# An adaptive layer-norm block with attention and a token-made feed-forward: first stage reordered by need, gate guard and residual base moved to the last pair, the adapter's token rows laid on all partitions by DMA

## The chip, the cores and the metric

The kernel runs on the 8 cores of one Trainium2 chip. Each core takes one batch row; they exchange nothing. The metric is the device time of the slowest core, in microseconds (us).

## What is computed

```python
mod = (silu(c) @ wmod).reshape(8, 6, 1, -1)          # c [8, 256], wmod [256, 1536]
sa, ca, ga, sb, cb, gb = (mod[:, j] for j in range(6))
ga, gb = (sign(g) * max(|g|, 0.25) for g in (ga, gb))       # sign(0) = 1; "the guard"
h = layernorm(x) * (1 + ca) + sa                             # x [8, 1024, 256]
# attention: 16 heads of 64 over 1024 tokens, rope on q and k
n = layernorm(h) * ln_scale + ln_bias
q, k, v = (n @ down_q.T) @ up_q.T, (n @ down_kv.T) @ up_k.T, (n @ down_kv.T) @ up_v.T
x = x + ga * (softmax(rope(q) @ rope(k).T / 8) @ v @ w_out.T + h)
h = layernorm(x) * (1 + cb) + sb
even, odd = h[:, 1:17][:, ::2], h[:, 1:17][:, 1::2]          # 16 tokens of h
m1 = (even[:, :4, :, None] * odd[:, :4, None, :]).reshape(-1, 1024, 256)
m2 = (even[:, 4:, :, None] * odd[:, 4:, None, :]).reshape(-1, 256, 1024)
x = x + gb * (gelu(h @ (W1 + scale * m1).T + b1) @ (W2 + scale * m2).T + b2)
```

## The kernel before

Everything is fp32; most products on TensorE (PE) are made of three passes over high and low parts. ScalarE (ACT) writes the high part, VectorE (DVE) or GpSimd (POOL) the low one. Each engine runs a program written out by hand. PSUM has two chains of banks: T banks, which ACT empties, and M banks, which DVE empties (the trace names an M bank M, R or O by its place in PSUM). The whole order of both chains is fixed at build time from the tables below.

**First stage.** SP loads x in two halves, small constants, `wd`, pair weights, `wv`, `cos_sin`; ACT's queue loads `wm`, the weights of `mod`, in 512 KB (`wm_first_in`: sa, ca) and 1024 KB (`wm_rest_in`). PE runs idle products that feed nothing (`keep_clock`, L647), then the rows sa, ca (L469), the columns sb, cb (L659) and the rows ga, gb (L469). DVE makes layer-norm statistics (L1097 to L1111), the modulated `hbuf`, and again statistics of `hbuf`; POOL the reciprocal root (L998) and the splits of weights (L1013, L1015). ACT writes `nbuf`. PE transposes it (`turn_h`, L477), multiplies by `wd` (`down`, L485) into `c_h` and `c_l`, and makes q and k of head pair 0 (`first_proj`, L495). DVE forms the guard of ga, gb (L1349 to L1355) and half 0 of the residual base `xres = hbuf * ga + x` (L1362, L1367); POOL makes half 1 (L1031, L1034). V is made in 16 units of three products (L524): four ahead of the first maxima, eight between them, two after, two in step 0. Row maxima of the scores (L541 on PE, L1202 on DVE) go over PE (L548), ACT (L857) and a DMA into `mrows`; only then can scores of the pair start.

**Steps 0 to 7**, one head pair each. PE makes scores (L731) less the maxima (L744), ACT takes the exponential `Pt` (L928), PE multiplies by V (L776), POOL adds `Pt` into `acc` (L1075) for the sums. Tables `FIRST`, `STEP` and `LAST` give slots to what lies between: maxima of this and the next pair, rope of the next, `invert` (L1213; DMAs to `inverse_sums` and back into `rb`) and `normalise` (L1218) of the pair before. The weights W1, W2 of the feed-forward (8 loads of 256 KB into `w_sb`) are loaded in steps 1 to 4.

**Last pair.** Half 0's sums come as columns (L566, L1223), are spread by PE (L577), half 0 is normalised (L1229) and projected by `wo` (`out_proj`, L589; quarter 0). DVE adds the residual (L1237, L1239), then the second layer norm of the quarter; PE turns it (L600), ACT writes it as `h3T`, `h_h` (L833).

**Tail.** `TAIL_PE`, `TAIL_DVE`, `TAIL_ACT` are the orders from here. DVE writes scaled odd tokens (L1252) and the even tokens on a diagonal, `D_sb` (L1255); four products with ones (`lora`, L608) spread them over all partitions in M banks, and L1277 adds their outer products to `w_sb`. ACT and DVE split the weights (L956, L1288). Quarters 1 to 3 follow through `out`, norm, `turn`, `ffn1` and `ffn2` (L615), gelu on ACT (L969, L973).

Of the kernel before, what the change touches and what calls it, by code (L numbers as in the profile page):

```python
# [50 lines left out]
V_EARLY, V_LATE, V_RATE = 4, 14, 100  # L51
# [18 lines left out]
def product(slot, n):  # L70
# [27 lines left out]
BEFORE_MOD, BEFORE_H, BEFORE_C = 14, 24, 4  # L98
# [14 lines left out]
W_PIECES = {p: [(2 * p - 2, 9), (2 * p - 1, 11)] for p in range(1, 5)}  # L113
# [29 lines left out]
def m_unit(p, what, n):  # L143
# [25 lines left out]
def m_order():  # L169
    units = [("mod", 0, 0), ("mod", 0, 1), ("mod", 0, 2)]  # L170
# [26 lines left out]
def t_order():  # L197
# [3 lines left out]
    units += [(what, 0, 3) for what in ("proj", "swap")]  # L201
# [24 lines left out]
NORMS = [("x", 0), ("x", 1), ("h", 0), ("h", 1)] + [("x1", q) for q in range(QUARTERS)]  # L226
NORM_TILES = HALVES + HALVES + [range(q * TPQ, (q + 1) * TPQ) for q in range(QUARTERS)]
# [7 lines left out]
def build(nc, x, w_pair, w_swap, w_v, w_down, w_out, w1, w2, ln_cols, b1_cols, b2, lora_scale,  # L235
# [7 lines left out]
    with ctx:
# [129 lines left out]
        def _(sp):  # L373

            for half in range(NHALF):
# [1113 lines left out]
```

## Time and profile before

| | us |
|---|---|
| median of 3 runs (the runs) | 492.07 (486.77, 492.07, 492.41) |
| the profiled execution | 487.56 |
| its span, core 2 | 485.8 |
| spans of the cores | 474.6 to 485.8 |

All rows are of one profiled execution and of its slowest core, core 2, unless a core is named. Times count from the span's first instruction; 487.56 - 485.8 = 1.76 us lie outside it. Busy shares of the span: PE 95%, DVE 71%, POOL 69%, ACT 47%. In timeline rows the columns are start, duration of the group, engine, line, operation, output<-inputs, count, and in brackets the idle time before with what ended it.

### The profile page before, as it was taken

What the parts mean: (1) busy time and instruction counts of PE and PEld (TensorE: products, weight loads), DVE (VectorE), ACT (ScalarE), POOL (GpSimd) and SP (SyncE); (2) the same over time, 40 slices, a digit from 0 to 9 for tenths busy, and PEclk for the clock granted to TensorE, in tenths of its full rate; (3) what the DMA queues carried; (4) which work ended last, traced back from release to release, by engine and by line L of the source; (5) the groups of instructions that cost most, each with busy time, mean ns of one, the idle gap of its engine ahead of it and who ended that gap; (6) DMA issues with size and microseconds to landing.
All of it is one profiled execution on the core that took longest, in us unless ns stands there. A gap on an engine that the chain in (4) does not pass through costs nothing.

```text
span 485.8 us, 7703 instructions; the slowest of 8 cores (474.6 to 485.8 us)
## 1 busy us (share of the span) xinstructions
PE 460.1 (95%) x2764; PEld 279.4 (58%) x2764; DVE 344.7 (71%) x533; ACT 226.2 (47%) x445; POOL 335.4 (69%) x273
## 2 busy tenths in 40 slices
PE   4896999889999999999999999999999998999997
PEld 4574654445545455454554545545544574989997
DVE  2678869697789788878878978888753125676442
ACT  1252544444553645436454364543563323755560
POOL 2148608859889989998998998998899919202100
PEclk8599999999999999999999999999999899999999
DMA  7700030000130121111012011011004000000001
GB/s 196 220 2 0 0 110 0 2 1 2 45 81 20 44 58 41 46 47 55 11 36 87 12 46 46 0 45 47 1 2 132 2 1 0 1 2 10 13 23 43
DMA packets 13317, 18.57 MB, mean 38 GB/s; under 512 B 5728, under 2 KB 9312, under 8 KB 13024
## 3 DMA queue, kind: packets, MB, share of 16 engines
q1 hardware_dynamic: 12432, 16.45, 11.1%
q10 hardware_dynamic: 848, 1.64, 1.1%
q8 instruction: 22, 0.36, 0.3%
q14 instruction: 15, 0.12, 0.1%
HBM read 12.66 MB, written 1.11 MB: 28 GB/s over the span
## 4 chain that ended last, share of the span: by engine, by line
PE 80%; DVE 9%; DMA 4%; issue 3%; ACT 2%; ACTq 0%; DVEq 0%
PE O L776 20%; PE T L731 16%; PE M L541 9%; PE T L744 5%; PE R L495 5%; PE M L615 4%; DVE mxp L1202 4%; PE T L615 4%; PE M L589 4%; DMA VS<-in_w_mod 3%; PE T L524 2%; PE T L556 1%; PE R L589 1%; PE O L647 1%; DVE q_low L1194 1%
## 5 line engine op out<-in xcount | busy, mean ns | idle before, releaser
L1075 POOL TENSOR_TENSOR acc<-acc,Pt 128x512 f32<-128x512 f32 x192 | 249.9, 1322 | 23.9 <-ACT Pt L928 12.7
L928 ACT ACTIVATE Pt<-T 128x512 f32<-128x512 f32 x256 | 135.6, 605 | 151.2 <-PE T L744 151.1
L1202 DVE TENSOR_REDUCE mxp<-M 128x2 f32<-128x1024 f32 x120 | 146.9, 1224 | 50.6 <-PE M L541 47.2
L776 PE MATMUL O<-Pt,Vp 128*64 128x512 f32 x512 | 126.1, 611 | 0.0
L776 PEld LDWEIGHTS O<-Pt,Vp 128*64 128x64 f32 x512 | 31.3, 137 | 61.3 <-issue 40.7
L541 PE MATMUL M<-k_high,q_high 64*128 64x512 f32 x251 | 59.3, 453 | 5.5 <-DVE mxp L1202 4.9
L541 PEld LDWEIGHTS M<-k_high,q_high 64*128 64x128 f32 x251 | 24.5, 183 | 63.2 <-DVE mxp L1202 31.9
L1075 POOL TENSOR_TENSOR acc<-Pt 128x512 f32<-128x512 f32 x32 | 40.5, 1287 | 18.6 <-ACT Pt L928 18.6
L998 POOL TENSOR_TENSOR rstd<-ve,neg_half 128x4 f32<-128x4 f32 (+1 forms) x8 | 9.2, 1147 | 62.7 <-DVE ve L1111 62.7
L731 PE MATMUL T<-q_high,k_high 64*128 64x512 f32 x256 | 51.6, 398 | 0.2 <-ACT VS L816 0.2
L731 PE MATMUL T<-q_high,k_low 64*128 64x512 f32 x256 | 50.5, 390 | 0.0
L731 PE MATMUL T<-q_low,k_high 64*128 64x512 f32 x256 | 50.4, 390 | 0.0
L744 PE MATMUL T<-mrows,spread 64*128 64x512 f32 x256 | 47.9, 389 | 1.2 <-DMA mrows<-top 1.2
L731 PEld LDWEIGHTS T<-q_high,k_high 64*128 64x128 f32 x256 | 24.1, 185 | 8.2 <-ACT Pt L928 2.0
L744 PEld LDWEIGHTS T<-mrows,spread 64*128 64x128 f32 x256 | 24.0, 184 | 6.8 <-DMA mrows<-top 1.6
L731 PEld LDWEIGHTS T<-q_high,k_low 64*128 64x128 f32 x256 | 24.2, 184 | 5.5
L731 PEld LDWEIGHTS T<-q_low,k_high 64*128 64x128 f32 x256 | 24.2, 184 | 5.2
L969 ACT ACTIVATE hid<-T,b_t 128x256 f32<-128x256 f32 x32 | 13.3, 465 | 20.4 <-PE T L615 20.4
L589 PE MATMUL M<-wo,VS 128*128 128x256 f32 x96 | 21.6, 381 | 0.0
L1178 DVE TENSOR_TENSOR swapped<-R,cos_sin 128x512 f32<-128x512 f32 x28 | 19.1, 681 | 3.4 <-PE R L495 3.4
L589 PEld LDWEIGHTS M<-wo,VS 128*128 128x128 f32 x96 | 18.1, 190 | 5.2 <-issue 2.9
L1181 DVE STREAM_SHUFFLE swapped<-swapped 128x512 f32<-128x512 f32 x28 | 20.7, 740 | 0.0
(197 smaller groups left out, 696.7 us busy)
## 6 DMA issues: line engine op xcount, KB each, us to landing
Vp<-VS SPq DMA_DIRECT2D x8, 512.0 KB, 2.9
rb<-inverse_sums SPq DMA_DIRECT2D x14, 256.0 KB, 3.9
w_sb<-in_w SPq DMA_DIRECT2D x8, 256.0 KB, 3.1
xt<-in_x SPq DMA_DIRECT2D x2, 512.0 KB, 8.6
VS<-in_w_mod ACTq DMA_DIRECT2D x1, 1024.0 KB, 15.9
wp<-in_w_pair SPq DMA_DIRECT2D x8, 128.0 KB, 3.1
cos_sin<-in_rope SPq DMA_DIRECT2D x1, 1024.0 KB, 13.8
wo<-in_w_out SPq DMA_DIRECT2D x1, 1024.0 KB, 4.9
```

The source lines that it names most:

```text
L495: mm = pe.matmul(bank[:, :], weights(w, kind), (c_h, c_l)[m][:, kind, cols], start=(i == 0), stop=(i == len(PASSES) - 1))
L541: pe.matmul(bank[:, :], q_high[p % 2][head(h), t * P:(t + 1) * P], k_high[p % 2][head(h), half * HALF:(half + 1) * HALF], start=True, stop ...
L589: mm = pe.matmul(bank[:, t * D:(t + 1) * D], VS[:, f, (TPQ * q + t) * P:(TPQ * q + t + 1) * P], wo[:, f, :], start=(f == 0), stop=(f == NP ...
L615: mm = pe.matmul(bank[:, cols], of(weights[w], k), of(moving[m], k), start=(k == 0 and i == 0), stop=(k == n - 1 and i == len(PASSES) - 1))
L731: pe.matmul(banks[h][:, :], keys[head(h), kk], queries[head(h), q], start=(n == 0), stop=False)
L744: pe.matmul(TB[T_AT["score", p, 2 * i + h] % T_RING][:, :], spread[head(h), :], mrows[head(h), q], start=False, stop=True).then_inc(t_read ...
L776: mm = pe.matmul(OB[DH * h:DH * h + DH, :], Vp[u][:, k, DH * h:DH * h + DH], Pt[:, (2 * i + h) % P_RING, :], start=(k == 0), stop=(k == NT ...
L928: act.activation(Pt[:, j % P_RING, :], bank[:, :], ACT.Exp, scale=SCALE).then_inc(t_used, 1)
L1075: added = pool.tensor_tensor(sl, Pt[:, (j - 2 + h) % P_RING, :] if k == 1 else sl, Pt[:, (j + h) % P_RING, :], ALU.add)
L1178: dve.tensor_tensor(part, RB[:, :], cos_sin[:, 1, cols], ALU.mult).then_inc(stage_done, 1)
L1181: dve.stream_shuffle(part, part, NEIGHBOURS).then_inc(stage_done, 1)
L1202: dve.tensor_reduce(mxp[:, part, at:NT:TPH, m % 2], MM[:, :, :], AX.X, ALU.max).then_inc(m_used, 2)
```

## The change

1. **First stage.** SP issues every load, in this order: x half 0, `wm` for sa and ca, x half 1, `ident`, `ln_t`, `wd`, `wp0`, `ws`, `cos_sin`, `wv`, `wp1`, the rest of `wm`, the late constants. DVE takes half 0 of x through `hbuf` before it looks at half 1. PE turns each tile of `nbuf` as it comes. The columns sb, cb and rows ga, gb follow `first_proj(3)`, in T banks. `keep_clock` runs 22, 32, 3, 8 and 3 products (14, 24, 4 before; the trace counts each twice). No unit of V stands ahead of the maxima, four (two before) behind their rows, four (two) in step 0.
2. **Guard and residual base** leave the first stage and stand in `LAST` on DVE: five operations on 128x512 for both gates, one 128x256 row, two of 128x1024 for each half.
3. **W loads**: all eight in the last step, when both halves of the base are made.
4. **Adapter.** `D_sb` and the four products with ones are gone. PE transposes 8 even tokens back (`back`), ACT copies them, SP writes them to DRAM and reads them as two 512 KB loads broadcast to all partitions (`laid`); L1308 in after.py reads that. Tail orders change.

```diff
-V_EARLY, V_LATE, V_RATE = 4, 14, 100
+V_EARLY, V_LATE, V_RATE = 0, 12, 100
...
-LAST = A[0] + A[1] + A[2] + SUM + A[3] + A[4] + dve_item("invert") + A[5] + ROWS2 + \
-       [(None, "normalise", 0), (21, "column", 0), (22, "inverse", 0), (23, "out", 0),
-        (None, "norm", 0), (31, "turn", 0), (None, "spread", 0)]
...
+A = maxima_items("max2", EARLY, (1, 3, 5, 7, 9, 10.5))
+LAST = A[0] + A[1] + A[2] + SUM + A[3] + A[4] + A[5] + [(12, "rows2", 1)] + dve_item("invert") + dve_item("guard") + \
+    dve_item("base", 0) + dve_item("normalise") + [(21, "column", 0), (22, "inverse", 0)] + dve_item("base", 1) + \
+    [(23, "out", 0), (None, "norm", 0), (31, "turn", 0), (None, "spread", 0)]
...
-W_PIECES = {p: [(2 * p - 2, 9), (2 * p - 1, 11)] for p in range(1, 5)}
+W_PIECES = range(8)
...
-NORMS = [("x", 0), ("x", 1), ("h", 0), ("h", 1)] + [("x1", q) for q in range(QUARTERS)]
+NORMS = [("x", 0), ("h", 0), ("x", 1), ("h", 1)] + [("x1", q) for q in range(QUARTERS)]
...
+                if p == NP - 1:
+                    sp.wait_ge(base_done, NHALF)
+                    for n in W_PIECES:
                         load_w(n)
+                    sp.wait_ge(t_used, T_AT["back", 0, 0] + 1)
+                    sp.dma_start(odd_d, rb[0:2 * LORA, 0:D]).then_inc(odd_out, 16)
+                    sp.wait_ge(odd_out, 16)
+                    for second in range(2):
+                        rows = slice(LORA * second, LORA * (second + 1))
+                        sp.dma_start(laid[:, rows, :].rearrange("p r d -> p (r d)"),
+                                     odd_d[rows, :].rearrange("(a r) d -> a (r d)", a=1).partition_broadcast(P))\
+                            .then_inc(laid_in[second], 16)
...
+            def base(half):
+
+                tiles = slice(TPH * half, TPH * (half + 1))
+                dve.tensor_tensor(xres[:, tiles, :], hbuf[:, tiles, :], row(2, TPH), ALU.mult).then_inc(gated_h, 1)
+                dve.wait_ge(gated_h, half + 1)
+                dve.tensor_tensor(xres[:, tiles, :], xres[:, tiles, :], xt[:, tiles, :], ALU.add).then_inc(base_done, 1)
...
+                dve.wait_ge(laid_in[second], 16)
                 for a in range(TPL):
                     i = TPL * part + a
-                    even = bank[:, a * D:(a + 1) * D]
+                    even = laid[:, TPL * n + a, :]
```

The order of three places, first before, then after the change. PE's program from its start (O, M, R and T are banks of PSUM; VS holds `wm` there), before:

```order
L647 MATMUL O<-ones 128x128 x14
L469 MATMUL M<-VS,silu_bc 128x512 x2
L659 MATMUL M<-silu_c,VS 128x1 x8
L469 MATMUL R<-VS,silu_bc 128x256 x4
L647 MATMUL O<-ones 128x128 x24
L477 MATMUL T<-ident,nbuf 128x128 x8
L647 MATMUL O<-ones 128x128 x4
L485 MATMUL M<-hT,wd 128x512 x4
L477 MATMUL T<-ident,nbuf 128x128 x8
```
and after:
```order
L663 MATMUL O<-ones 128x128 x22
L482 MATMUL M<-VS,silu_bc 128x512 x2
L663 MATMUL O<-ones 128x128 x32
L491 MATMUL T<-ident,nbuf 128x128 x8
L663 MATMUL O<-ones 128x128 x3
L500 MATMUL M<-hT,wd 128x512 x2
L500 MATMUL R<-hT,wd 128x512 x2
L663 MATMUL O<-ones 128x128 x8
L510 MATMUL M<-c_h,wp_h 128x512
...
L510 MATMUL T<-c_h,w_swap_l 128x512
L689 MATMUL T<-silu_c,VS 128x1 x8
L482 MATMUL T<-VS,silu_bc 128x256 x4
```

The columns and the rows ga, gb left the start of the program and stand behind the last product of pair 0; the first turn now follows the first row alone.

DVE in the last pair, from its last maximum to quarter 0's residual, before:

```order
L1213 RECIPROCAL rc<-cs 128x16
L1202 TENSOR_REDUCE mxp<-M 128x2
L1209 TENSOR_REDUCE mx<-mxp 128x8
L1218 TENSOR_TENSOR VS<-VS,rb 128x1024
L1223 RECIPROCAL columns<-R 128x8
L1229 TENSOR_TENSOR VS<-VS,M 128x512
L1237 TENSOR_TENSOR M<-M,mod_rows 128x512
L1239 TENSOR_TENSOR xres<-M,xres 128x512
```
and after:
```order
L1226 RECIPROCAL rc<-cs 128x16
L1260 TENSOR_SCALAR guard<-mod_rows 128x512
L1261 TENSOR_SCALAR guard<-mod_rows 128x512
L1263 TENSOR_TENSOR guard<-guard,mod_rows 128x512
L1264 TENSOR_SCALAR guard<-guard 128x512
L1266 SCALAR_TENSOR_TENSOR mod_rows<-guard 128x512
L1270 TENSOR_TENSOR mod_rows<-mod_rows,b_bc 128x256
L1275 TENSOR_TENSOR xres<-hbuf,mod_rows 128x1024
L1277 TENSOR_TENSOR xres<-xres,xt 128x1024
L1231 TENSOR_TENSOR VS<-VS,rb 128x1024
L1236 RECIPROCAL columns<-M 128x8
L1242 TENSOR_TENSOR VS<-VS,M 128x512
```

In these rows L1231 is `normalise` and L1242 half 0's own. Eight operations came between `rc` and `normalise`; behind the last row shown stand L1275 and L1277 again, for half 1, ahead of the residual.

DVE in the tail, from the odd tokens on, before:

```order
L1252 TENSOR_SCALAR sodd<-h3T,ls_bc 128x16
L1255 TENSOR_TENSOR D_sb<-ident,h3T 128x8x128 x2
L1293 TENSOR_TENSOR h_l<-h3T,h_h 128x512
L1277 SCALAR_TENSOR_TENSOR w_sb<-R,sodd,w_sb 128x256 x4
L1277 SCALAR_TENSOR_TENSOR w_sb<-M,sodd,w_sb 128x256 x4
L1288 TENSOR_TENSOR w_l<-w_sb,w_h 128x2x512
L1237 TENSOR_TENSOR M<-M,mod_rows 128x512
L1239 TENSOR_TENSOR xres<-M,xres 128x512
```
and after:
```order
L1289 TENSOR_SCALAR sodd<-h3T,ls_bc 128x16
L1324 TENSOR_TENSOR h_l<-h3T,h_h 128x512
L1250 TENSOR_TENSOR M<-M,mod_rows 128x512
L1253 TENSOR_TENSOR xres<-M,xres 128x512
L1236 RECIPROCAL columns<-M 128x8
L1308 SCALAR_TENSOR_TENSOR w_sb<-laid,sodd,w_sb 128x256 x4
L1242 TENSOR_TENSOR VS<-VS,R 128x512
```

`D_sb` is gone, and quarter 1's residual and the columns stand ahead of the first sum of token rows.

## Rows read from the trace of the kernel before

**Rows 1.** Page: granted TensorE clock in 40 slices, tenths.
```profile
PEclk8599999999999999999999999999999899999999
```
**Rows 2.** Cores: span and granted clock of the fastest.
```profile
core 6: 474.6 us, clock 0.986
```
**Rows 3.** Windows of core 2: length, busy PE, PEld, DVE, ACT, POOL, clock.
```profile
68.80:109.00 40.20, 35.99 (x207) 18.56 (x208) 32.73 (x46) 19.36 (x38) 26.89 (x23) 1.00 0.00 1
109.00:149.50 40.50, 40.50 (x252) 20.77 (x250) 32.81 (x43) 20.64 (x43) 37.23 (x32) 1.00 0.15 44
```
**Rows 4.** Timeline, PE's start of core 2, then of cores 3 and 5.
```profile
13.99 3.75 PE L469 MATMUL M<-VS,silu_bc 128*128 128x512 f32 x4 [7.41 <-DMA VS<-in_w_mod]
17.82 3.57 PE L659 MATMUL M<-silu_c,VS 128*128 128x1 f32 x16
...
9.94 3.75 PE L469 MATMUL M<-VS,silu_bc 128*128 128x512 f32 x4 [3.27 <-DMA VS<-in_w_mod]
...
17.05 1.84 PE L659 MATMUL M<-silu_c,VS 128*128 128x1 f32 x16
```
**Rows 5.** Timeline, DVE of the residual base; PE behind it.
```profile
37.96 3.37 DVE L1362 TENSOR_TENSOR xres<-hbuf,mod_rows 128x1024 f32<-128x1024 f32 x1
...
46.48 0.67 PE L495 MATMUL M<-c_h,wp_h 128*128 128x512 f32 x1 [2.51 <-DVE c_l L1148]
```
**Rows 6.** Chain of core 2, four units of V ahead of the maxima.
```profile
52.46 2.74 PE T L524 x12
```
**Rows 7.** Core 6: first maximum and the row's transpose.
```profile
46.44 0.50 PE L541 MATMUL M<-k_high,q_high 64*128 64x512 f32 x1
57.94 0.27 PE L548 MATMUL T<-ident,mx 128*8 128x128 f32 x1 [0.76 <-ACT VS L816]
```
**Rows 8.** Timeline, last pair of core 2.
```profile
363.76 16.79 POOL L1075 TENSOR_TENSOR acc<-acc,Pt 128x512 f32<-128x512 f32 x12
370.52 0.25 DVE L1213 RECIPROCAL rc<-cs 128x16 f32<-128x16 f32 x1 [1.04 <-DMA cs<-sums]
377.91 1.49 DVE L1218 TENSOR_TENSOR VS<-VS,rb 128x1024 f32<-128x1024 f32 x1 [5.86 <-DMA rb<-inverse_sums]
384.00 1.54 PE L577 MATMUL M<-ident,columns 128*64 128x128 f32 x16 [0.39 <-DVE columns L1223]
```
**Rows 9.** Timeline, tail: DVE beside POOL's additions.
```profile
406.04 1.30 DVE L1252 TENSOR_SCALAR sodd<-h3T,ls_bc 128x16 f32<-128x16 f32 x1 [6.14 <-ACT h_h L833]
407.26 3.42 DVE L1255 TENSOR_TENSOR D_sb<-ident,h3T 128x1024 f32<-128x1024 f32 x2
410.60 1.75 DVE L1293 TENSOR_TENSOR h_l<-h3T,h_h 128x512 fp32r<-128x512 f32 x1
403.40 8.39 POOL L1075 TENSOR_TENSOR acc<-acc,Pt 128x512 f32<-128x512 f32 x5
```
**Rows 10.** Line L1218 in all steps: ns, least, median, most.
```profile
L1218 DVE TENSOR_TENSOR VS<-VS,rb x7: 1333/1348/1593, 150.3 to 377.9; 128x1024 f32<-128x1024 f32 x7
```
**Rows 11.** Timeline, tail: PE.
```profile
410.83 1.10 PE L608 MATMUL R<-D_sb,ones 128*128 128x512 f32 x2 [1.27 <-DVE D_sb L1255]
427.18 7.07 PE L589 MATMUL M<-wo,VS 128*128 128x256 f32 x32
```
**Rows 12.** Chain, tail: ffn1(0), ffn2(0), out(3); ACT: last of turn(1).
```profile
417.91 6.10 PE T L615 x48
440.82 5.75 PE M L615 x48
446.57 6.91 PE R L589 x32
...
427.43 0.57 ACT L833 ACTIVATE h_h<-T,mod_t 128x256 fp32r<-128x256 f32 x1
```
**Rows 13.** DMA issues: KB each, us to landing.
```profile
rb<-inverse_sums SPq DMA_DIRECT2D x14, 256.0 KB, 3.9
```

More of the change, by code:

```diff
@@ L163 @@
-TAIL_ACT = [("w_high", 0), ("w_high", 1), ("gelu", 0), ("norm", 1), ("gelu", 1), ("turn", 1), ("w_high", 2), ("w_high", 3),
-            ("gelu", 2), ("norm", 2), ("gelu", 3), ("turn", 2), ("gelu", 4), ("norm", 3), ("gelu", 5), ("turn", 3),
-            ("gelu", 6), ("gelu", 7)]
+TAIL_PE = [("back", 0), ("out part", 0), ("out part", 1), ("column", 1), ("inverse", 1), ("out", 2), ("ffn1", 0), ("turn", 1),
+           ("ffn1", 1), ("turn", 2), ("ffn2", 0), ("out", 3), ("ffn1", 2), ("turn", 3), ("ffn2", 1), ("ffn1", 3), ("ffn2", 2),
+           ("ffn2", 3), ("ffn2", 4)]
@@ L208, in t_order @@
     for what, q in TAIL_PE:
-        units += [("turn", 0, q)] if what == "turn" else \
+        units += [(what, 0, q)] if what in ("turn", "back") else \
             [("ffn1", q, bank) for bank in range(NH // 2)] if what == "ffn1" else []
@@ L373, in _, with load_x @@
         def _(sp):
[L375 removed]
+            def load_x(half):
                 sp.dma_start(xt[:, half * TPH:(half + 1) * TPH, :],
@@ L602, in turn, with back @@
                 mm.then_inc(t_ready, 1)
-            def lora(n):
-                bank = m_bank("lora", NP - 1, n)
-                pe.wait_ge(spread_done, KD)
-                pe.matmul(bank[:, :], ones[:, :], D_sb[:, TPL * n:TPL * (n + 1), :, :],
-                          start=True, stop=True).then_inc(m_ready, 1)
+            def back():
+                bank = t_bank("back", 0, 0)
+                pe.wait_ge(t_used, T_AT["turn", 0, 0] + 1)
+                for k in range(KD):
+                    mm = pe.transpose(bank[0:2 * LORA, k * P:(k + 1) * P], h3T[:, k, 1:1 + 4 * LORA:2], ident[:, :])
+                mm.then_inc(t_ready, 1)
             def split_product(bank, weights, moving, cols, n, of):
@@ L654, in _ @@
             mod_row(m_bank("mod", 0, 0), slice(0, 2 * D), 0).then_inc(m_ready, 1)
+            keep_clock(BEFORE_H)
+            pe.wait_ge(low_in, 16 * LOW)
+            turn_h(0)
+            keep_clock(BEFORE_DOWN)
+            for kind in (1, 0):
+                down(kind, 0)
+            keep_clock(BEFORE_C)
+            first_proj(0)
+            turn_h(1)
+            keep_clock(BEFORE_DOWN1)
+            for kind in (1, 0):
+                down(kind, 1)
+            for n in range(1, 4):
+                first_proj(n)
             pe.wait_ge(wm_rest_in, 16)
-            bank = m_bank("mod", 0, 1)
+            bank = t_bank("mod", 0, 1)
             for j in range(2 * KD):
@@ L795, in _ @@
                     turn(n)
-                elif what == "lora":
-                    lora(n)
+                elif what == "back":
+                    back()
                 elif what == "ffn1":
@@ L1393, in _ @@
                         spread_tokens()
+                    elif what == "guard":
+                        guard_gates()
+                    elif what == "base":
+                        base(n)
                     elif what == "max2":
```

225 lines of the change are left out of this document (100 added, 125 removed).

## The prediction

> **What bounds the kernel now.** I read the cores first: they span 474.6 to 485.8 us, core 6 [rows 2] being the fastest, so 11 us lie between cores that run the same program. Then the slices of the granted clock [rows 1]: it is full but for the second slice (half: 1.2 of 2.4 GHz), its neighbours and one dip in the last pair, so PE is slowed only near the start. The windows come next [rows 3]: an inner step (109 to 149.5 us) has PE busy for all of its 40.5 us, step 0 for 35.99 of 40.2 us. The inner six steps are PE's and the change does not touch them. What can move is the first stage (scores of pair 0 start at 68.8 us, where the window begins), step 0, the last pair and the tail.
>
> **First stage.** The first row of `mod` waits for its weights until 13.99 us after 7.41 us of idle PE, and then runs at the lower clock: 3.75 us, then the columns 3.57 us, where core 5 takes 1.84 us for the same columns [rows 4]. On core 3 the weights were there by 9.94 us [rows 4]. The change puts them second in SP's queue, ahead of x's half 1, and keeps PE busy longer, so I take core 3's landing and the higher clock for the slow cores: row from 10.0, done at 11.9 (half of 3.75) instead of 17.8. Each step of half 0 follows it: `nbuf`, turn, `down`. By my walk through the new order `down` of half 0 ends at 27.6, of half 1 at 37.9 us.
>
> The other part is the residual base. L1362 took 3.37 us on 128x1024 beside POOL [rows 5], L1367 3.28 us; the low half of c waits behind them and PE starts `first_proj` 1 at 46.48 after 2.51 us of idling, with products of 0.63 instead of 0.40 us. With both gone PE has nothing to wait for there: projections 1 to 3 (18 products of 0.23 us) end at 37.9 + 4.2 = 42.1. New on this path are columns and rows ga, gb: 1.84 + about 1.97 = 3.8 us at the higher clock. Four units of V, 2.74 us [rows 6], leave it. So the maxima start at about 46 (before 55.1). They take 46.44 to 57.94 = 11.5 us [rows 7], which gives 57.5 for the transposed row; behind it now stand four units of V, 2.74 us, in place of two, and scores start at 57.5 + 0.3 + 2.74 = 60.6 to 60.9, 7.9 us earlier than 68.8. Loads on one queue can cost a little of this; I take **-7.0**. Bounds: -7.9, and -2.0 if the weights land as late as before, on an idle and slow PE (the base's share is then kept, and the rows of ga, gb cost 3.8 on the path).
>
> **Step 0.** Two more units of V, 2.74 / 4 = 0.69 us each. PE has 4.2 us of gaps there [rows 3], but these are waits in the chain of T and M banks; a unit falls in a gap only by luck. I take **+1.2**, bounds +0.6 and +1.4.
>
> **Last pair.** Before, DVE idles 5.86 us until `rb` lands at 377.91 [rows 8]. Into this comes the guard (0.42, 0.42, 0.60, 0.42, 0.65 us by the forms of 128x256 and 128x512 that other lines take, an estimate), the bias row 0.42 and half 0's base, 2 x 1.21 us (the shorter of the two L1255, whose sum is 3.42 [rows 9]): 5.35 us of DVE's own work, from 371.95. By that alone it ends at 377.3, just ahead of `rb`, at no cost. But POOL makes 12 additions one behind another in 16.79 us [rows 8]. What a DVE operation with all operands in SBUF meets beside such additions is shown by [rows 9]: a DVE operation on 16 elements took 1.30 us, two of 128x1024 3.42 us, one of 128x512 1.75 us; four operations with some 3.2 us of own work took 406.04 to 412.3, and five additions took 8.39 us, 1.68 each where 12 took 1.40. They take turns. [Rows 10] speak against it: L1218, also wholly in SBUF and beside additions, 1.35 us at the median. It is a single operation, which waits for the rest of one addition at most; the new ones are eight in a row, each let in behind a whole addition. I go by [rows 9], as the nearer: 8 x (1.15 + own) = 9.2 + 5.35 from 371.95 is 386.5, less a first wait partly over: base done at 386.2, `normalise` to 388.5, columns 388.75, and PE's L577 at 389.05 where it was 384.00 [rows 8]: **+5.05**. POOL's own additions end about 2 us later, at 382.8, and L566 at 384.8, still ahead of the columns. Half 1's base hides behind out(0), 7.1 us of PE. Bounds: 0 (by [rows 10], 8 operations at 1.1 times their own), and +6.8 (PE idle for over 5 us and then started at the lower clock). The slot of `rows2` moved by one gives 0.2 to 0.4 us, which I count in this.
>
> On this place the Trainium skill bears, "SBUF — State Buffer", "Who interferes with whom": DVE in a two-port mode, or with two inputs in SBUF beside a GpSimd operation that reads SBUF, shares one port pair with GpSimd, and one holds it for the whole instruction while the other is shut out. By that rule all eight take turns, as in [rows 9], and the term is near +5; by [rows 10] alone it would be near 0.
>
> **W loads** move from steps 1 to 4, where they cost nothing, to behind half 1's base (about 393.5 us). At 3.1 us and eight of them, with the rate of `rb` [rows 13] at least 65 GB/s and several at once, I expect 401 to 404; first use is about 415. Zero; if the cover went, each us of lateness would count.
>
> **Tail.** Removed from PE's path: four products with ones, 3.5 us (two are 1.10 with the next already in the pipe), and the wait of 1.27 us for `D_sb` [rows 11]. Added: `back`, four small transposes, under 0.3 us. The laid rows go ACT, SP, DRAM and back: sent at 407.0; in the last pair the way of `rc` out and back as `rb` took 377.91 - 370.77 = 7.1 us [rows 8], which gives 414.1, and by my walk DVE needs them at 415.5. Zero. Lost: out(2), 7.07 us [rows 11], stood between turn(1) and ffn1(1) and covered ACT's and DVE's work for quarter 1. Now ffn1(1) follows turn(1) directly. The last `h_h` of turn(1) ended 428.0 - 417.9 = 10.1 us after ffn1(0) began [rows 12], the low half ends 0.7 later, but PE is free after 6.1 + 0.6: about 4.1 us of idling, not there before. Also out(2) waits some 1.6 us for inverse(1), queued on DVE behind the first `lora`. Walking to out(3): 448.0 in place of 446.57 [rows 12], so +1.4; and +1.0 for the lower clock after an idle of 4.1 us (0 to 1.75). **+2.4**, bounds -3.5 (all waits covered, products saved) and +3.2.
>
> **Sum:** -7.0 + 1.2 + 5.05 + 2.4 = +1.65 us. On the profiled execution 487.56 + 1.65 = 489.2; that one lies 4.5 us under the median 492.07 of the runs and 0.8 over the fastest. I say 489: no change that can be told, since a measurement of this kernel tells about 2% (9.8 us) from none.
>
> **Rivals.**
> A, turns cost little and the tail is covered: the new DVE operations run as L1218 does [rows 10]; -7.9 + 0.6 + 0 - 3.5 = -10.8, 476.8 us. For it: 5.35 us of work fit a wait of 5.86. Against: [rows 9]. Cases between it and the forecast (last pair +1, tail +1) give about 483.
> B, the loads on one queue land late (the slower side): all inputs share SP's queue; if `wm` for the first row lands at 14 or later, behind x, PE idles longer and is again at the lower clock. First stage -2.0, with the lower clock after the wait in the last pair (+6.8) and the rest as forecast: -2.0 + 1.2 + 6.8 + 2.4 = +8.4, 496.0. It decides from a landing of about 14 us on. For it: core 2's 13.99, 4 us behind core 3 [rows 4], so landings vary. Against: 512 KB less is ahead of it. With landings past 15.5 it would cross +9.9 and be slower.
> C, the laid rows come too late: a chain of two DMAs, the second of 512 KB where `rb` of 256 KB took 3.9 [rows 13]. If the double size costs 3.9 us more, 414.1 + 3.9 = 418.0 is 2.5 us behind the need, and inverse(1) and out(2) stand behind the first `lora` on DVE: +2.5, 491.7.
> D, the first stage isn't by need after all: POOL's casts of weights fall beside DVE's work on half 1 and take turns with it, as the base did (two waits of about 2 us, [rows 5] against 1.21 for such an operation alone), and `down` of half 1 comes 4 us later: first stage -3, 493.2.
>
> **How the numbers follow.** Forecast 0.50, A with its neighbours 0.25 (nearly all of it under 482.2, the bound of 2%, for the full A), B 0.12, C 0.08, D 0.05. Range 478 to 498: from just above full A to just above B; about one in ten lies out on each side. Faster by over 2%: 0.22, all of A; slower by over 2%, over 501.9: 0.06, the worst of B; within: 0.72.
>
> **What would show it.** Right: the first row of `mod` near 10 us; maxima from about 46; scores of pair 0 near 61; in the last pair DVE operations of 0.4 us shown at 1.3 to 1.6 and inverse(0), L577 before, some 5 us later against `rc` than before; PE idle about 4 us ahead of ffn1(1). Wrong: DVE's eight operations done ahead of `rb`; `laid` waited for; PE's columns of `mod` waiting for the rest of `wm`; an inner step longer than 40.5 us.

## The result and the profile after

The changed kernel took 492.03 us (median of 11 runs) where the kernel before took 488.21 (median of 11 on the same occasion); the ratio is 1.0079, 95% interval 1.0054 to 1.0105. In some runs of most of these kernels some cores have a lower mean clock, and the ratios leave out those that this made longer by over 1.5%, or by over 1% on one die. It is slower by 0.8%, some 3.9 us: within 2%, but clearly on the other side of no change. The profiled execution took 492.00 us, its span 490.1 us on core 5.

The cores view of the changed kernel (span and mean granted TensorE clock):

```profile
core 2: 483.0 us, clock 0.993
core 5: 490.1 us, clock 0.975
core 6: 483.5 us, clock 0.989
```

Core 6 was the fastest before at 474.6 [rows 2]; it is at 483.5 now. It lost 9 us, a mean core 5.5, and the slowest core (core 2 before, core 5 after) 4. So the stages must be taken core by core. The table has them from the starts of the first products in the timelines of all eight cores: first score of pair 0, first transposed row of maxima of pair 1 and of pair 7 (L548 before, L563 after), first product of out(0), turn(0), the span's end. All in us.

| stage | before: least, mean, most | after: least, mean, most | mean change | core 2 before to core 5 after |
|---|---|---|---|---|
| start to scores of pair 0 | 59.5, 64.2, 68.8 | 58.4, 59.4, 60.2 | -4.8 | -8.9 |
| to pair 1's first row (step 0) | 44.3, 44.4, 44.4 | 45.7, 45.7, 45.8 | +1.35 | +1.45 |
| to pair 7's first row (steps 1 to 6) | 240.4, 241.5, 242.3 | 241.0, 241.5, 241.8 | 0.0 | +0.8 |
| last pair, to out(0) | 32.6, 33.8, 34.7 | 37.3, 38.3, 39.5 | +4.5 | +4.7 |
| out(0) to turn(0) | 14.9, 15.0, 15.2 | 14.9, 15.0, 15.0 | 0.0 | +0.1 |
| turn(0) to the end | 82.4, 82.4, 82.5 | 85.1, 86.9, 88.6 | +4.5 | +6.2 |

The last column sums to the 4.3 us between the spans, 490.1 - 485.8, but for rounding.

**The first stage** came out as planned. The timeline of PE on core 5 after the change, first at the start, then behind the last projection:

```profile
0.99 6.83 PE L663 MATMUL O<-ones 128*128 128x128 f32 x44 [0.99 <-POOL neg_half L1012]
7.91 1.96 PE L482 MATMUL M<-VS,silu_bc 128*128 128x512 f32 x4
...
41.79 1.84 PE L689 MATMUL T<-silu_c,VS 128*128 128x1 f32 x16
43.49 1.97 PE L482 MATMUL T<-VS,silu_bc 128*128 128x256 f32 x8
45.40 0.50 PE L556 MATMUL R<-k_high,q_high 64*128 64x512 f32 x1
```

The first row starts at 7.91 us right behind the filling and takes 1.96 us where it was 13.99 and 3.75 [rows 4]. The columns and rows ga, gb take 1.84 and 1.97 us behind the projections, with no idle time of PE ahead of them; maxima start at 45.40.

**The last pair** on DVE of core 5, from `rc` to the columns:

```profile
365.82 0.25 DVE L1226 RECIPROCAL rc<-cs 128x16 f32<-128x16 f32 x1 [0.91 <-DMA cs<-sums]
365.99 0.63 DVE L1260 TENSOR_SCALAR guard<-mod_rows 128x512 f32<-128x512 f32 x1
366.54 1.51 DVE L1261 TENSOR_SCALAR guard<-mod_rows 128x512 f32<-128x512 f32 x1
368.09 1.64 DVE L1263 TENSOR_TENSOR guard<-guard,mod_rows 128x512 f32<-128x512 f32 x1
369.65 1.52 DVE L1264 TENSOR_SCALAR guard<-guard 128x512 f32<-128x512 f32 x1
371.20 1.65 DVE L1266 SCALAR_TENSOR_TENSOR mod_rows<-guard 128x512 f32<-128x512 f32 x1
372.89 1.39 DVE L1270 TENSOR_TENSOR mod_rows<-mod_rows,b_bc 128x256 f32<-128x256 f32 x1
374.20 2.32 DVE L1275 TENSOR_TENSOR xres<-hbuf,mod_rows 128x1024 f32<-128x1024 f32 x1
376.56 2.17 DVE L1277 TENSOR_TENSOR xres<-xres,xt 128x1024 f32<-128x1024 f32 x1
378.65 2.28 DVE L1231 TENSOR_TENSOR VS<-VS,rb 128x1024 f32<-128x1024 f32 x1
```

and PE's inverse(0) there:

```profile
381.19 1.98 PE L592 MATMUL M<-ident,columns 128*64 128x128 f32 x16 [4.04 <-DVE columns L1236]
```

Seven of the eight operations take 1.4 to 2.3 us, though 128x512 alone is 0.4 to 0.7. `normalise` (L1231) starts 12.8 us behind `rc` instead of 7.4 [rows 8] and itself takes 2.28 us. The idle time in brackets is gone from DVE, and PE waits in its place.

**The tail** differs by core. The timeline of PE with column sums and inverse(1), and with the start of ffn1(1), on core 5:

```profile
411.53 1.84 PE L581 MATMUL M<-ones,acc 128*128 128x1 f32 x16
413.83 1.78 PE L592 MATMUL R<-ident,columns 128*64 128x128 f32 x16 [0.46 <-DVE columns L1236]
...
436.58 0.58 PE L631 MATMUL T<-h_h,w_h 128*128 128x256 f32 x1 [4.59 <-DVE h_l L1324]
```

and with out(2) on core 2:

```profile
407.83 1.84 PE L581 MATMUL M<-ones,acc 128*128 128x1 f32 x16
410.13 1.09 PE L592 MATMUL R<-ident,columns 128*64 128x128 f32 x16 [0.46 <-DVE columns L1236]
412.27 7.14 PE L604 MATMUL M<-wo,VS 128*128 128x256 f32 x32 [1.04 <-DVE VS L1242]
```

The chain of waits of core 5, with out(2) and ffn1(1):

```profile
416.49 9.32 PE M L604 x32
...
436.58 8.11 PE T L631 x48
```

The windows view of core 5 shows the clock in the same places (length, busy PE, PEld, DVE, ACT, POOL, then PEclk):

```profile
404.00:411.40 7.40, 7.15 (x36) 6.20 (x35) 2.04 (x2) 1.08 (x3) 5.70 (x5) 1.00 0.36 140
414.00:416.40 2.40, 1.62 (x16) 1.22 (x13) 1.97 (x6) 1.06 (x1) 0.00 (x0) 0.52 0.00 0
416.40:420.00 3.60, 3.51 (x8) 2.83 (x9) 2.90 (x13) 0.00 (x0) 1.62 (x1) 0.50 0.00 0
431.00:436.50 5.50, 0.99 (x9) 0.76 (x7) 3.57 (x8) 5.44 (x13) 1.94 (x2) 0.82 0.00 1
436.50:439.00 2.50, 2.42 (x11) 2.42 (x12) 1.27 (x2) 2.17 (x3) 1.28 (x1) 0.50 0.00 0
```

On core 5 PE got 0.52 of its clock from 414.0 on, in inverse(1), and 0.50 (1.2 of 2.4 GHz) in the first part of out(2): 1.78 us for what takes 1.09 on core 2, and 9.32 for 7.14. Cores 0, 1, 4 and 5 have it so and end 88.5 to 88.6 us behind turn(0); cores 2, 3, 6 and 7 don't and end at 85.1 to 85.3. Ahead of ffn1(1) PE idles 4.59 us on core 5, and the product starts at the lower clock: 8.11 us where ffn1(0) had taken 6.10 [rows 12]. Core 2 has this second fall too (7.4 us), without the first.

### The profile page after: what moved, and what is told of

Read it like the earlier page. It is cut to its first block, busy times and chain, and to the rows that moved or that the text cites. A ratio compares the mean times of both kernels' runs of the same rounds, so it can differ in the third digit from the quotient of the medians.

```text
span 490.1 us, 7793 instructions; the slowest of 8 cores (483.0 to 490.1 us)
## 1 busy us (share of the span) xinstructions
PE 463.7 (95%) x2810; PEld 283.8 (58%) x2810; DVE 349.2 (71%) x530; ACT 226.5 (46%) x447; POOL 327.6 (67%) x271
## 3 DMA queue, kind: packets, MB, share of 16 engines
q1 hardware_dynamic: 13280, 19.08, 12.8%
## 4 chain that ended last, share of the span: by engine, by line
PE 74%; DVE 14%; DMA 3%; issue 3%; ACT 3%; SPq 1%; POOL 1%; DVEq 0%; ACTq 0%
PE O L789 18%; PE T L744 14%; PE M L556 8%; PE T L757 5%; PE R L510 4%; DVE mxp L1215 4%; PE T L631 4%; PE M L631 4%; PE M L604 3%; PE R L604 3%; PE T L539 3%; DMA wd<-in_w_down 2%; PE T L571 1%; DVE VS L1231 1%; DVE stats L1113 1%
## 5 line engine op out<-in xcount | busy, mean ns | idle before, releaser
L1091 POOL TENSOR_TENSOR acc<-acc,Pt 128x512 f32<-128x512 f32 x192 | 250.2, 1324 | 25.6 <-ACT Pt L949 14.4
L789 PEld LDWEIGHTS O<-Pt,Vp 128*64 128x64 f32 x512 | 31.1, 137 | 61.2 <-issue 40.1
L556 PEld LDWEIGHTS M<-k_high,q_high 64*128 64x128 f32 x250 | 24.4, 183 | 63.3 <-DVE mxp L1215 32.8
L1091 POOL TENSOR_TENSOR acc<-Pt 128x512 f32<-128x512 f32 x32 | 41.7, 1324 | 15.5 <-ACT Pt L949 15.5
L1021 POOL TENSOR_TENSOR rstd<-ve,neg_half 128x4 f32<-128x4 f32 (+1 forms) x8 | 7.8, 975 | 63.4 <-DVE ve L1129 63.4
L631 PE MATMUL T<-h_h,w_h 128*128 128x256 f32 x64 | 19.6, 307 | 4.6 <-DVE h_l L1324 4.6
L990 ACT ACTIVATE hid<-T,b_t 128x256 f32<-128x256 f32 x32 | 13.3, 467 | 19.8 <-PE T L631 19.8
L663 PE MATMUL O<-ones 128*128 128x128 f32 x136 | 18.4, 299 | 1.0 <-POOL neg_half L1012 1.0
```

Of the source, the lines that this page charges most:

```text
L556: pe.matmul(bank[:, :], q_high[p % 2][head(h), t * P:(t + 1) * P], k_high[p % 2][head(h), half * HALF:(half + 1) * HALF], start=True, stop ...
L631: mm = pe.matmul(bank[:, cols], of(weights[w], k), of(moving[m], k), start=(k == 0 and i == 0), stop=(k == n - 1 and i == len(PASSES) - 1))
L789: mm = pe.matmul(OB[DH * h:DH * h + DH, :], Vp[u][:, k, DH * h:DH * h + DH], Pt[:, (2 * i + h) % P_RING, :], start=(k == 0), stop=(k == NT ...
L1091: added = pool.tensor_tensor(sl, Pt[:, (j - 2 + h) % P_RING, :] if k == 1 else sl, Pt[:, (j + h) % P_RING, :], ALU.add)
```

## The experiments

Three questions were open: what holds DVE in the last pair, what the tail lost (the order, the DMA or the clock), and which part made the gain of the first stage. Edits are to the changed kernel unless said.

**e1: guard and base behind half 0's own normalise.**

```diff
-LAST = A[0] + A[1] + A[2] + SUM + A[3] + A[4] + A[5] + [(12, "rows2", 1)] + dve_item("invert") + dve_item("guard") + \
-    dve_item("base", 0) + dve_item("normalise") + [(21, "column", 0), (22, "inverse", 0)] + dve_item("base", 1) + \
+LAST = A[0] + A[1] + A[2] + SUM + A[3] + A[4] + A[5] + [(12, "rows2", 1)] + dve_item("invert") + \
+    dve_item("normalise") + [(21, "column", 0), (22, "inverse", 0)] + dve_item("guard") + dve_item("base", 0) + dve_item("base", 1) + \
```

> Edit to the changed kernel: in the last pair the guard, the bias row and both halves of the residual base stand on DVE behind half 0's own normalise (beside out(0)) instead of ahead of pair 6's normalise. Theory (DVE and POOL take turns on operations wholly in SBUF, so the eight operations pushed normalise, the column inverse and PE's inverse(0) back): from the transposed row of the last pair to inverse(0) it is 14.5 to 15.8 us in the changed kernel and 11.4 to 11.8 before; here it returns to 11.4 to 11.8, and inverse(0) to out(0) to between 2.7 and 4.4. The whole of the last pair, from its first row to out(0), is 4 us shorter than 37.3 to 39.5. out(0), 7.1 us of PE, hides the moved work, so that turn(0) comes 14.9 us behind out(0) as before. Time: 492.0 - 4 = 488. Rival (the clock is the cause, not the wait: PE idles there for other reasons): row to inverse(0) stays over 14. Second rival: the moved operations end behind out(0) and delay its residual: out(0) to turn(0) grows to over 16.

Measured: 487.66 us, ratio to before 1.0006 (0.9980 to 1.0031). From the last pair's second row of maxima to inverse(0) 12.1 us on all eight cores (14.5 to 15.8 in the changed kernel, 11.4 to 11.8 before, which it was expected to reach), the last pair 33.2 to 35.0 with a mean of 34.5 (38.3 and 33.8), out(0) to turn(0) 14.9 to 15.0. DVE on core 6 in e1:

```profile
370.16 2.04 DVE L1231 TENSOR_TENSOR VS<-VS,rb 128x1024 f32<-128x1024 f32 x1 [6.91 <-DMA rb<-inverse_sums]
...
377.66 1.25 DVE L1260 TENSOR_SCALAR guard<-mod_rows 128x512 f32<-128x512 f32 x1
378.83 1.48 DVE L1261 TENSOR_SCALAR guard<-mod_rows 128x512 f32<-128x512 f32 x1
380.35 0.69 DVE L1263 TENSOR_TENSOR guard<-guard,mod_rows 128x512 f32<-128x512 f32 x1
380.96 0.42 DVE L1264 TENSOR_SCALAR guard<-guard 128x512 f32<-128x512 f32 x1
...
387.37 0.70 DVE L1250 TENSOR_TENSOR R<-R,mod_rows 128x512 f32<-128x512 f32 x1
```

The first two of the guard still take turns with POOL (1.25, 1.48 us); then POOL's additions are at an end and the same operations take 0.69 and 0.42. The last of the base ends at 387.35 and the residual follows with no gap. The same work costs some 4 us at one place and under 1 us at the other. Both rivals fall.

**e9: the same operations, with POOL's additions in the last pair cut to 16 columns.**

```diff
-                        sl = acc[:, p % 2, h, half * HALF:(half + 1) * HALF]
+                        n_add = 16 if p == NP - 1 else HALF
+                        sl = acc[:, p % 2, h, half * HALF:half * HALF + n_add]
...
```

It leaves out most of the sums of the last pair.

> Edit to the changed kernel: in the last pair alone POOL adds 16 columns of each piece of exponentials instead of 512, so that the sums of that pair leave out the rest (they keep older values in those columns). Nothing on DVE, PE or ACT changes. Theory (the eight operations of guard and base take turns with POOL's additions, each waiting for a whole one): they run at their own length, 0.4 to 0.7 us each for the guard instead of 1.4 to 1.65, 1.2 for the base's instead of 2.2; normalise begins when its row of inverse sums lands, about 12 us behind rc at most, and from the last pair's transposed row to inverse(0) it is at most 12 us instead of 14.5 to 15.8. In the tail, the 16-element operation (1.34 us in the changed kernel) takes under 0.4. Rival (the operations are slow by themselves there): durations stay at 1.4 us and more.

DVE on core 6 of e9, last pair and the 16-element operation of the tail:

```profile
364.30 0.41 DVE L1262 TENSOR_SCALAR guard<-mod_rows 128x512 f32<-128x512 f32 x1
364.75 0.69 DVE L1264 TENSOR_TENSOR guard<-guard,mod_rows 128x512 f32<-128x512 f32 x1
365.36 0.45 DVE L1265 TENSOR_SCALAR guard<-guard 128x512 f32<-128x512 f32 x1
366.91 1.22 DVE L1276 TENSOR_TENSOR xres<-hbuf,mod_rows 128x1024 f32<-128x1024 f32 x1
370.81 1.23 DVE L1232 TENSOR_TENSOR VS<-VS,rb 128x1024 f32<-128x1024 f32 x1 [1.43 <-DMA rb<-inverse_sums]
...
398.63 0.23 DVE L1290 TENSOR_SCALAR sodd<-h3T,ls_bc 128x16 f32<-128x16 f32 x1 [6.16 <-ACT h_h L844]
```

With the large additions gone, 0.41, 0.69, 0.45 and 1.22 us; all eight operations are done 1.43 us ahead of the row of inverse sums, row to inverse(0) is 12.1 us, and the 16-element operation takes 0.23 us for 1.34. The kernel's time, 490.87 us, holds tails at a lower clock and isn't used. The additions are the cause. The rule that the prediction takes from the Trainium skill, "SBUF — State Buffer", "Who interferes with whom", says that these operations are shut out while an addition holds the shared ports; the trace agrees with it for eight operations in a row, 1.4 to 2.3 us each beside additions and 0.4 to 1.2 without. The single L1218 of [rows 10] did not tell against it: where it took 1.33 to 1.35 us it had begun 0.25 us before an addition ended. On core 6 of the kernel before, it began at one that had nearly all of its time to run:

```profile
367.82 2.23 DVE L1218 TENSOR_TENSOR VS<-VS,rb 128x1024 f32<-128x1024 f32 x1 [5.23 <-DMA rb<-inverse_sums]
```

**e3: the tail's tables as before the change.**

```diff
-TAIL_PE = [("back", 0), ("out part", 0), ("out part", 1), ("column", 1), ("inverse", 1), ("out", 2), ("ffn1", 0), ("turn", 1),
...
+TAIL_PE = [("back", 0), ("out part", 0), ("out part", 1), ("column", 1), ("ffn1", 0), ("inverse", 1), ("turn", 1),
+           ("out", 2), ("ffn1", 1), ("turn", 2), ("ffn2", 0), ("out", 3), ("ffn1", 2),
...
```

`TAIL_DVE` and `TAIL_ACT` follow.

> Edit to the changed kernel: the tail's tables are those of the kernel before but for the four products with ones (ffn1(0) ahead of inverse(1), out(2) between turn(1) and ffn1(1)); the token rows still come by DMA. Theory (the tail lost by its new order, not by the DMA): turn(0) to the end is 82.4 us before and 85.2 to 88.6 after the change; here it is 80.5 to 82.5, as two products with ones (1.7 us) are saved behind turn(1), and those ahead are replaced by a wait for the laid rows (landed some 10.2 us behind turn(0), first ffn1 at 14.1 to 14.4 behind it). Rival (the rows by DMA come too late for this order, which is why the order was changed): ffn1(0) starts over 15.5 us behind turn(0) and the end is at 83.5 or later. No core has out(2) at the lower clock by the first theory, half of them have by a rival in which the clock falls by column sums alone.

Measured: 487.33 us, ratio 0.9995 (0.9960 to 1.0030); turn(0) to the end 81.4 to 81.8 us on five cores, 82.9 on three, which is over the 82.5 that was expected. It is 3.6 to 5.7 us less than in the changed kernel (85.2 against 81.6, 88.6 against 82.9 at the middle of each kind), so the order lost them and the DMA did not. The rows do bound this order, though: on core 6 the chain goes through both DMAs, and ffn1(0) could have begun earlier:

```profile
401.51 1.33 DMA odd_rows<-rb
402.86 3.89 DMA laid<-odd_rows
406.77 2.83 DVE w_sb L1308 x7
```

No core had out(2) at the lower clock. But on the three cores with 82.9, ffn1(0) ran so in part, 8.2 to 8.7 us long; on core 5 it began behind 2.07 us of waiting, and in its windows the clock was 0.75 from 410 to 413 us and 0.50 from 413 to 417.

**e2: filling in the tail's gaps.**

```diff
+                elif what == "fill":
+                    pe.wait_ge(o_used, 2 * NP)
+                    keep_clock(n)
...
+TAIL_PE = [("back", 0), ("out part", 0), ("out part", 1), ("column", 1), ("fill", 3), ("inverse", 1), ("fill", 5), ("out", 2), ("ffn1", 0), ("turn", 1),
+           ("fill", 17), ("ffn1", 1), ("turn", 2), ("ffn2", 0), ("out", 3), ("ffn1", 2), ("turn", 3), ("ffn2", 1), ("ffn1", 3), ("ffn2", 2),
```

> Edit to the changed kernel: products that feed nothing stand in the tail where PE idles: 3 between column 1 and inverse 1, 5 between inverse 1 and out(2), 17 between turn(1) and ffn1(1). Theory (the tail's extra 3.4 us on half of the cores is out(2) run at the lower clock after sparse products and two short waits, and 0.7 to 1.5 us more is ffn1(1) begun at the lower clock after 4.6 us of idling): turn(0) to the end is 85.2 or 88.6 us by core in the changed kernel; here the 88.6 is gone, all cores are between 83.5 and 85.5, out(2) takes 7.1 us and ffn1(1) 5.8 on all. Slowest core 3 to 4 us shorter. Rival (the clock falls for a reason that idling has nothing to do with, such as what the other cores do): the two kinds of cores remain, 85.2 and 88.6. Second rival: the filling itself stands on the path and all cores are at 86.

Measured: 487.84 us, ratio 1.0009 (0.9991 to 1.0027); turn(0) to the end 84.1 to 84.2 us on all eight cores. Core 0 of e2, the timeline of PE in the tail, and ffn1(1) in the chain:

```profile
411.79 1.84 PE L581 MATMUL M<-ones,acc 128*128 128x1 f32 x16
413.50 0.92 PE L663 MATMUL O<-ones 128*128 128x128 f32 x6
414.34 1.09 PE L592 MATMUL R<-ident,columns 128*64 128x128 f32 x16
415.37 1.38 PE L663 MATMUL O<-ones 128*128 128x128 f32 x10
416.58 7.07 PE L604 MATMUL M<-wo,VS 128*128 128x256 f32 x32
```

```profile
434.46 6.01 PE T L631 x48
```

Work that computes nothing, added on PE, makes this kernel 4 us faster than the changed one: the two kinds of cores are gone. Cores that had 85.2 gain 1.0 (ffn1(1) in 6.0 us), those with 88.6 gain 4.4. Of the remaining 84.2 - 82.4 = 1.8 us some 0.4 is the filling itself, behind which out(2) starts 14.8 us after turn(0) where it started at 14.4 on core 2. The rest goes with the order, idle time that filling only occupies; e3, in the order of before, has none of it on five cores.

**e10: the filling at out(2) alone.** The edit is e2's without ("fill", 17).

> Edit to the changed kernel: of the filling of e2 only the 3 products between column 1 and inverse 1 and the 5 between inverse 1 and out(2). Theory (two separate falls of the clock: at out(2) on about half of the cores, 3.4 us, and at ffn1(1) on all, 1 us): turn(0) to the end is 85.0 to 85.4 on every core, out(2) takes 7.1 us and ffn1(1) 6.7 to 7.5. Rival (one cause only): 84.2 as in e2.

Inconclusive. In the profiled run a granted clock of 0.81 came on all eight cores in out(0) and stayed to the end, with short falls to 0.50 (turn(0) to the end 95.7 to 98.2 us); in each of the three others at least four cores had a mean clock of 0.95 or less. So its 503.36 us can't be set beside e2. In that profile out(2) took 8.4 us on all cores, but inverse(1) took 1.91 on five of them and 1.21 on three: beside 0.81 the filling did not keep the clock on the five. That the two falls of the clock are separate rests on cores 2, 3, 6 and 7 of the changed kernel, which have the second alone.

**e4: wm through ACT's queue again.** The two loads of `wm` go back to ACT's queue, behind `c`; SP's other loads stay in their new order.

> Edit to the changed kernel: only wm, the weights of mod, is loaded through ACT's queue again, in both parts, as before the change. Theory (the early first row, 7.9 to 9.5 us on all cores against 9.9 to 14.0 before, comes from the place of wm in SP's queue, second behind half a megabyte of x, with its rest at the end): here the first row is at 9.9 to 14 again with the cores spread by some 4 us, and scores of pair 0 start at 60 to 64 instead of 58.4 to 60.2, unequal by core. Rival (the gain of the first stage is from the residual base that left it; the queue does little): the first row moves by less than 1.5 us on the slowest core, and scores start at 59 to 61.

Measured: 496.3 us, ratio 1.0167 (1.0138 to 1.0196). PE of core 5 in e4:

```profile
14.39 3.75 PE L480 MATMUL M<-VS,silu_bc 128*128 128x512 f32 x4 [5.47 <-DMA VS<-in_w_mod]
```

The DMA view of its first 30 us (KB each, us to landing):

```profile
VS<-in_w_mod ACTq DMA_DIRECT2D x1, 512.0 KB, 13.0
```

and of core 5 in the changed kernel:

```profile
VS<-in_w_mod SPq DMA_DIRECT2D x1, 512.0 KB, 6.5
```

The first row is at 11.0 to 14.4 us, scores start at 61.4 to 66.1, the slowest later than the 64 that the theory gave; 512 KB take 13.0 us in ACT's queue (9.6 to 13.0 by core) and 6.5 in SP's behind half of x (6.3 to 8.1). The rival falls. The Trainium skill, "DMA: Bandwidth & Descriptors", "Queues, rings and completion order", says that each DMA engine alternates between the queues that have work. The trace agrees that both queues moved data at once (1.06 MB in SP's and 0.57 MB in ACT's within the first 10 us of core 5); why the last part of the 512 KB landed only at 14.2 us it does not show.

**e8: the kernel before, with guard, bias row and base moved behind half 0's own normalise.** DVE only copies the two rows in the first stage; the W loads are all in the last step. First-stage load order, V, tail and the products with ones are as before.

```diff
-            for n in range(2):
-                given, sign, size = bank[:, n * D:(n + 1) * D], guard[:, 0, n, :], guard[:, 1, n, :]
...
+            dve.tensor_copy(mod_rows[:, 2:4, :], bank[:, :].rearrange("p (n d) -> p n d", d=D)).then_inc(m_used, 1)
```

> Edit to the kernel before: guard, bias row and residual base of both halves leave the first stage (DVE copies the two rows of mod there) and stand in the last pair behind half 0's own normalise; the W loads come in the last step. All else is as before. Theory (in the kernel before, half of the cores lose 5.9 us in the first stage, 54.8 against 48.9 us from the first row of mod to the first score, to the base on DVE and POOL and to the lower clock that PE gets after waiting for it): here it is 46 to 49 us on all cores, the last pair stays at 32.6 to 34.8 and the tail at 82.4, and the time is 4 to 7 us shorter, a ratio of 0.988. Rival (the 54.8 comes from the late first row, 14 us, and the clock there): the four cores whose first row comes at 14 keep 53 or more.

Measured: 481.67 us, ratio 0.9886 (0.9848 to 0.9925) from three runs; the fourth took 495.4 us, with two cores at a mean clock of 0.93. From the first row of mod to the first score 46.8 to 49.4 us on all cores; before it was 54.8 on four cores and 48.9 to 49.2 on the others. Scores start at 58.5 to 63.2, the last pair takes 33.0 to 34.5, the tail 81.3 to 82.8. One idea of the change, at another place in the last pair, is worth 1.1% by itself. The rival falls: cores 0 and 4 had their first row at 13.8 and 14.1 and still took 49. What is gone is the wait of PE for the low half of c and the lower clock behind it; `first_proj` 1 has no idle time ahead on core 4, and its first product takes 0.47 us, where [rows 5] had 2.51 and 0.67:

```profile
42.49 0.47 PE L494 MATMUL M<-c_h,wp_h 128*128 128x512 f32 x1
```

From the first turn to the maxima it is 18.8 us on all eight cores. It was 23.8 to 24.4 on cores 0, 2, 3 and 4 before, and 19.5 to 21.0 on the others, which had no lower clock there and so had less to lose.

**e7: V placed as before.**

```diff
-V_EARLY, V_LATE, V_RATE = 0, 12, 100
+V_EARLY, V_LATE, V_RATE = 4, 14, 100
```

> Edit to the changed kernel: the units of V are placed as before the change, four ahead of the maxima, two behind their rows, two in step 0. Theory (V is work on PE's path wherever it stands, so its place moves time from one stage to the other): scores of pair 0 start 1.4 us later (2.74 ahead, less 1.37 behind the rows), at 59.8 to 61.6, unless PE waits there for the maxima anyway; step 0, from scores to the second row of pair 1, is 44.3 to 44.4 us instead of 45.7; the time within 1 us of the changed kernel's 492. Rival (units in step 0 cost more than they save ahead): time 1 to 2 us shorter.

Step 0, measured to pair 1's first row, took 44.3 to 44.4 us on all cores, 1.4 less; scores started at 59.9 to 61.2, on one core at 64.0, the mean 60.8 for 59.4. In the stages ahead of the tail the place of V costs nothing either way. The total, 501.83 us, ratio 1.0300 (1.0274 to 1.0326), tells nothing of V: in all four runs six cores had a mean clock of 0.951 or less. In the profiled one they had 0.81 in the tail and took 96.3 to 97.3 us there, the two others 87.3 and 87.5. So the expected total, within 1 us of 492, stays unmeasured.

**e5, e6, e11: towards the better kernel.** e5 joins e1 and e3. e6 adds ("fill", 8) between column 1 and ffn1(0), and puts ("lora", 2) ahead of ("inverse", 1) on DVE. e11 is e6 with V as in e7.

> Edit to the changed kernel: the two edits of e1_guard_behind (guard and base behind half 0's own normalise) and e3_tail_order (the tail's order of before) together. Theory (the two losses are separate in place and so add): last pair, first row to out(0), 33.2 to 35.0 us as in e1, turn(0) to the end 81.4 to 82.9 as in e3; the slowest core some 3.5 us under the 485.5 of e3, the time 483 to 485, a ratio to before of 0.990. Rival (the W loads, which wait for the base, now come 5 us later and, with the laid rows, hold up the tail): turn(0) to the end is over 84.

> e5_both, and 8 products that feed nothing between column 1 and ffn1(0), where PE idled 2 us in e3 and three cores then ran at the lower clock; the third set of token rows is added ahead of inverse(1) on DVE, which idled 4.3 us there. Theory (the 1.5 us between e3's two kinds of cores, 81.4 and 82.9, is the clock after that idling): turn(0) to the end is 81.0 to 81.5 on every core. Time 482 to 484, ratio 0.988, below both kernels. Rival (the filling stands on the path, as ffn1(0) could have begun earlier): all cores 82.5 or more.

> e6_best with the units of V placed as before the change. Theory (the place of V moves time but costs none): scores start at 60 to 62 on most cores, step 0 takes 44.35 us, last pair 33.2 to 35, turn(0) to the end 81.4 to 82.6; the slowest core is at 478 to 481 and the time 481 to 483, no other than e6's 482. Rival (V in step 0 costs PE's path more than V ahead of it): 1 to 2 us under e6.

Measured: e5 0.9964 (0.9916 to 1.0012), from its runs of 482.86 and 488.41 us, the second with the clock of 0.81 on four cores; e6 0.9896 (0.9859 to 0.9934), from 481.85 and 482.46 us; e11 483.48 us in its fastest run, no ratio. Their other runs, 9 of 11, 4 of 6 and 3 of 4, took 489.87 to 508.62 us, each with cores at a mean clock of 0.964 or less; the medians of all runs are 490.19, 492.34 and 490.99. The last pair is 33.2 to 35.0 in all three. On cores at full clock the tail is 83.6 to 85.1 in e5, 81.9 and 82.6 in e6, 81.7 to 82.7 in e11. e5 missed its 81.4 to 82.9, and e6 its 81.0 to 81.5. In e5 ffn1(0) starts 14.9 to 16.0 us behind turn(0), where it was 13.3 to 13.9 in e3; the loads of `laid` were issued 2.7 to 3.5 us behind the write of `odd_rows`, 1.3 to 1.4 in e3. That is the rival's direction, the write having to share with the later W loads; but in e6, with the same W loads, it was 1.3 to 1.4 again, so the cause stays open. In the runs where all cores had the full clock e6 beats both kernels, and e8 does so with less. Whether e5, e6 and e11 bring the clock of 0.81 on by themselves is not shown: 4 of 17 runs of the kernel before, made beside e5 to e8, took 492.68 to 496.93 us.

## Why the prediction came out as it did

- **The forecast as a whole was wrong in its sign.** It summed to +1.65 us on the profiled execution, 489.2, and read this as no change beside a median of 492.07 of three runs; the measured change is +3.9. The range of 478 to 498 held the time. The median of before over 11 runs is 488.21, so the three it was set against stood high, and 487.56 was the better basis. Between the slowest cores the sum is 2.7 us short (4.35 for 1.65). The tail has 3.8 us more than its term, steps 1 to 6 have 0.8 that is no change in the mean, and the first stage gave 1.9 more than forecast.
- **First stage, -7.0:** measured -8.9 on the slowest cores, past its own bound of -7.9. The first row came at 7.9 to 9.5 us, earlier than core 3's 9.94 which the term took, and the maxima started at 45.4 where "about 46" was said. Both halves of the mechanism are shown, the queue by e4 and the base by e8. What the term did not see is that a mean core gained only 4.8: four cores had no lower clock behind the base and less to lose there.
- **Step 0, +1.2:** measured +1.35 in the mean (e7 undoes it).
- **Last pair, +5.05:** measured +4.7 on the slowest, +4.5 in the mean. The mechanism, turns with POOL's additions, is shown by e9, but that the size fits is in part luck. The term put all of it into a later inverse(0), which came 2.7 to 4.0 us later against the last row of maxima on the same core. The rest lies behind it: inverse(0) to out(0) took 4.4 to 5.3 us for 2.7 to 4.4, some of it at the lower clock. Against `rc`, where the prediction looked for some 5 us, it was 1.9 (15.4 on core 5, 13.5 on core 2 before), as `rc` itself now stands behind the last maximum. The lower bound, from [rows 10], was the wrong reading.
- **W loads and the laid rows, 0:** right in the changed kernel; no DVE row waits for `laid`. Rival C did not come. e3 shows the rows on the path once the order is a better one.
- **Tail, +2.4, bounds -3.5 to +3.2:** this is the step that failed. It measured +6.2 on core 5, above its own upper bound. The walk held, and where out(2) ran at full clock the tail cost 2.7 to 2.9 us. Missing was a second fall of the clock: inverse(1) and the first part of out(2), moved next to the sparse column sums with a wait of 0.46 us between, ran at half clock on four cores, +3.4 us, and these four are the four longest cores (486.7 to 490.1 us). The term had priced the clock only behind the 4.1 us of idling that it found, and that idling (4.59 measured) came too. Why four cores and not the others is open.
- **Rivals.** A is refuted by the rows, D by the first stage. B's late landing did not come; its lower clock behind the wait in the last pair did, at 1.4 us in the mean between inverse(0) and out(0).

## What to carry to other kernels

A gap on DVE is only as long as it looks if no GpSimd operation on SBUF runs beside it: count one whole addition for each DVE operation on SBUF in a row, and move such a chain to where GpSimd rests, as e1 and e8 did. When products are brought together that PE waits for, look at the clock of the next long product, core by core. Filling the gaps gave back 1.0 to 4.4 us of the tail here, the old order 3.6 to 5.7. And judge a stage by its slowest and its fastest cores apart: a gain that only the slow cores can have is half used up when the cost behind it falls on all.

## What was not expected of the hardware

- 16 sparse products (column sums, 1.84 us) and a wait of 0.46 us were followed by half clock from 414.0 us on in core 5, ahead of the next wait, and so on four cores and not on the four others, in the same program and run. With 8 filling products there, some 2 us, it was at full on all eight (e2).
- A third level. In e5 core 0 had 0.81 in the tail while core 2 had 1.00 (windows of core 0, then PEclk as before):

```profile
445.00:455.00 10.00, 10.00 (x56) 9.12 (x55) 3.12 (x13) 2.35 (x6) 0.71 (x1) 0.81 0.06 21
455.00:465.00 10.00, 10.00 (x77) 10.00 (x77) 4.16 (x9) 6.12 (x13) 1.28 (x1) 0.81 0.01 2
```

  Cores 0, 1, 4 and 5 had it in that run, with a tail of 90.2 to 90.8 us; in e10 all eight. The Trainium skill, "TensorE: Matmul & The Clock Gate", "Seeing it yourself", tells of a limiter that takes a whole die to 13/16 of the clock, 0.8125, once three of its cores run dense products. The level agrees; in e5 it was two cores of each die and not the two others, though all eight run the same program.
- The same 512 KB, issued at 1.2 us, landed after 13.0 us or 6.5 us by its queue (e4; the rest of `wm` moved with it).
